# A recommendation tower: a group's table rows from its own ten gathers, written in 128-byte runs

## What was changed

The ids are laid out so that one gather fetches 4 fields of 32 samples, one row of 128 bytes to each of 128 partitions; ten gathers make a group. SyncE waits for those ten, writes the group with three DMAs (the last two are the repeated fields) in runs of 128 bytes, waits for them, and issues the group's loads. TensorE's transposes of x move behind products 0 to 2 and the transposes of the hidden half, and ScalarE's copies follow that order. In the diff NI is 10, TURN 21 and AGAIN 5.

```diff
-    XROWS = TURN + F
+    AGAIN = -(-(TURN - 3) // 4)
+    XROWS = F + 4 * (AGAIN + 1)
+    GATHER, WRITE = 16 * NI, 16 * 3
-        gath = sb("gath", [P, NG, RUN, D])
+        gath = sb("gath", [P, NG, NI, D])
         @block.gpsimd
-            for b in range(NB):
-                if b >= NG:
-                    k = last_granule(b - NG)
-                    pool.wait_ge(s_x[k % NX], written(k))
-                for j in range(RUN):
+            for k in range(NK):
+                if k >= NG:
+                    pool.wait_ge(s_x[(k - NG) % NX], WRITE * ((k - NG) // NX + 1))
+                for i in range(NI):
                     pool.indirect_dma_start(...)
         @block.sync
             for k in range(NK):
-                for b in range(batches_ahead(k - 1), batches_ahead(k)):
-                    write_units(b)
-
-                sp.wait_ge(s_x[k % NX], written(k))
+                rows = xs_d[k, 0:4 * NI, :].rearrange("(i q) (s d) -> (q s) i d", q=4, d=D)
+                more = xs_d[k, F:F + 4 * (AGAIN + 1), :].rearrange("(i q) (s d) -> (q s) i d", q=4, d=D)
+                sp.wait_ge(s_gath[k % NG], GATHER * (k // NG + 1))
+                sp.dma_start(rows, gath[:, k % NG, :, :]).then_inc(s_x[k % NX], 16)
+                sp.dma_start(more[G:P, 0, :], gath[G:P, k % NG, 0, :]).then_inc(s_x[k % NX], 16)
+                sp.dma_start(more[:, 1:1 + AGAIN, :], gath[:, k % NG, 1:1 + AGAIN, :]).then_inc(s_x[k % NX], 16)
+
+                sp.wait_ge(s_x[k % NX], WRITE * (k // NX + 1))
                 if k >= NO:
                     sp.wait_ge(s_z, 2 * NP * (k - NO + 1))
                 for n, (first, step) in enumerate(SHIFTS):
                     sp.dma_start(op[:, k % NO, n, :], plane(k, first, step)).then_inc(s_op[k % NO][n], 16)
...
         @block.scalar
                 if k > 0:
                     copy_hidden(k - 1)
+                if k > 0:
+                    copy_hiddenT(k - 1)
                 if k < NK:
                     place_x(k)
                 if k > 0:
-                    copy_hiddenT(k - 1)
                     copy_pg(k - 1)
         @block.tensor
                 if k < NK:
-                    transpose_x(k)
                     main(k, (0, 1, 2))
                 if k > 0:
                     transpose_hidden(k - 1)
                 if k < NK:
+                    transpose_x(k)
                     main(k, (3, 4))
```

More of the change, by code:

```diff
@@ L1, in build @@
-def build(nc, ctxT, ids, base, table, w1a, w1b, ident, w2, w1fa, w1fb, wt1c, wt1f, bt1, wt2, bt2, wt3, out):
+def build(nc, ctxT, ids, table, w1a, w1b, ident, w2, w1fa, w1fb, wt1c, wt1f, bt1, wt2, bt2, wt3, out):
     from contextlib import ExitStack
@@ L33, in build @@
     TILES = 2 * TH
[L34 to L37, removed]
+    NI = ids.shape[2]
     PL = len(SHIFTS)
@@ L97, in sem @@
             return ctx.enter_context(nc.semaphore(name))
-        ids_sb = sb("ids_sb", [P, RUN, NB], I32)
-        base_sb = sb("base_sb", [P, NB], I32)
+        ids_sb = sb("ids_sb", [P, NK + 1, NI], I32)
         ident_f = sb("ident_f", [P, P])
@@ L171, in _ @@
             pool.wait_ge(s_idx, 1)
-            for b in range(NB):
-                if b >= NG:
-                    k = last_granule(b - NG)
-                    pool.wait_ge(s_x[k % NX], written(k))
-                for j in range(RUN):
+            for k in range(NK):
+                if k >= NG:
+                    pool.wait_ge(s_x[(k - NG) % NX], WRITE * ((k - NG) // NX + 1))
+                for i in range(NI):
                     pool.indirect_dma_start(
-                        out=gath[:, b % NG, j, :], out_offset=None, in_=table,
-                        in_offset=bass.IndirectOffsetOnAxis(ap=ids_sb[:, j, b:b + 1], axis=0)).then_inc(s_gath[b % NG], 16)
+                        out=gath[:, k % NG, i, :], out_offset=None, in_=table,
+                        in_offset=bass.IndirectOffsetOnAxis(ap=ids_sb[:, k, i:i + 1], axis=0)).then_inc(s_gath[k % NG], 16)
         @block.sync
@@ L183, in _ @@
             sp.dma_start(ids_sb[:, :, :], ids).then_inc(s_ids, 16)
-            sp.dma_start(base_sb[:, :], base).then_inc(s_ids, 16)
             def plane(k, first, step):
                 return bass.AP(xs_d.tensor, (k * XROWS + first) * COLS, [[COLS, F], [step * COLS, BLOCKS], [1, COLS]])
[L190 to L199, removed]
-            for k in range(NK):
-                for b in range(batches_ahead(k - 1), batches_ahead(k)):
-                    write_units(b)
-                sp.wait_ge(s_x[k % NX], written(k))
+            for k in range(NK):
+                rows = xs_d[k, 0:4 * NI, :].rearrange("(i q) (s d) -> (q s) i d", q=4, d=D)
[5 more added lines that the diff above has]
+                sp.wait_ge(s_x[k % NX], WRITE * (k // NX + 1))
                 if k >= NO:
@@ L219, in _ @@
         def _(dve):
-            dve.wait_ge(s_ids, 32)
-            nc.vector.tensor_tensor(ids_sb[:, :, :], ids_sb[:, :, :], base_sb[:, :].unsqueeze(1).to_broadcast([P, RUN, NB]),
+            dve.wait_ge(s_ids, 16)
+            nc.vector.tensor_tensor(ids_sb[:, 0:NK, :], ids_sb[:, 0:NK, :], ids_sb[:, NK:NK + 1, :].to_broadcast([P, NK, NI]),
                                     ALU.add).then_inc(s_idx, 1)
@@ L536 @@
     rows = BLOCKS * fields
-    run, lanes = 16, 128
-    padded_fields = 40
+    granule, quads = 32, 4
+    groups = -(-fields // quads)
     padded = np.concatenate([w1[:, :hidden], np.zeros((1, hidden), w1.dtype)])
@@ L559 @@
     starts = np.cumsum([0] + [t.shape[0] for t in tables])
-    field_of = np.arange(padded_fields) % fields
-    idx = ids[:, field_of].reshape(batch // run, run, padded_fields).transpose(0, 2, 1).reshape(-1, lanes, run).transpose(1, 2, 0)
-    base = np.tile(starts[field_of], batch // run).reshape(-1, lanes).T
+    field_of = [f % fields for f in range(groups * quads)]
+    idx = ids[:, field_of].reshape(batch // granule, granule, groups, quads).transpose(3, 1, 0, 2)
+    base = np.repeat(starts[field_of].reshape(groups, quads).T[:, None, None, :], granule, axis=1)
+    idx = np.concatenate([idx, base.astype(idx.dtype)], axis=2)
     arrays = {
         "ctxT": np.asarray(inputs["dense_ctx"]).T,
-        "ids": idx,
-        "base": base.astype(np.int32),
+        "ids": idx.reshape(quads * granule, batch // granule + 1, groups).astype(np.int32),
         "table": np.concatenate(tables),
@@ L583 @@
     out = nc.dram_tensor("out_y", (batch, 1), mybir.dt.float32, kind="ExternalOutput").ap()
-    build(nc, aps["ctxT"], aps["ids"], aps["base"], aps["table"], aps["w1a"], aps["w1b"], aps["ident"], aps["w2"],
+    build(nc, aps["ctxT"], aps["ids"], aps["table"], aps["w1a"], aps["w1b"], aps["ident"], aps["w2"],
           aps["w1fa"], aps["w1fb"], aps["wt1c"], aps["wt1f"], aps["bt1"], aps["wt2"], aps["bt2"], aps["wt3"], out)
```

## The computation

```python
e = jnp.stack([tbl_0[ids[:, 0]], ..., tbl_38[ids[:, 38]]], axis=1)   # 1024 x 39 x 32
def _cin_layer(h0, h, W):          # W as (39, Fi, 128)
    return jnp.einsum('bid,bjd,ijk->bkd', h0, h, W.reshape(F0, Fi, K))
conv1 = _cin_layer(e, e, W1)       # 128 outputs: 64 hidden, 64 final
conv2 = _cin_layer(e, conv1[:, :64, :], W2)
z = sum over d of concat([conv1[:, 64:, :], conv2], axis=1)
h = relu(concat([z, dense_ctx], axis=1) @ W_top1 + b_top1)
h = relu(h @ W_top2 + b_top2)
y = h @ W_top3
```

## The kernel as it stood

| | before |
|---|---|
| time, median of 3 (us) | 521.97 (521.21 to 523.91) |
| profiled execution: time, span (us) | 521.81, 520.0 |
| busy: TensorE, VectorE, ScalarE, GpSimd (us) | 418.3, 291.2, 286.9, 316.8 |
| chain that ended last | GpSimd 45%, TensorE 31%, issue 14%, DMA 5% |
| SyncE's queue (q1): packets, MB, share of 16 engines | 29,458, 89.85, 59.0% |
| SyncE waiting for gathers before it writes | 207.9 us in 20 waits |
| VectorE idle before its products, ended by the planes' DMA | 122.3 us of 179.9 |
| TensorE idle before the transposes of x, ended by the DMA of `xh` | 92.2 us |

### Profiler output for the unedited kernel

How to read it: one execution, slowest core, us unless ns; L and a number is a source line. 1 busy time by engine, 2 the same in 40 slices (tenths; PEclk the granted TensorE clock), 3 DMA queues, 4 the chain that set the end, 5 groups by cost and what they waited for, 6 DMA issues and landing times.

```text
span 520.0 us, 7082 instructions
## 1 busy us (share of the span) xinstructions
PE 418.3 (80%) x2304; PEld 223.2 (43%) x2304; DVE 291.2 (56%) x454; ACT 286.9 (55%) x915; POOL 316.8 (61%) x324
## 2 busy tenths in 40 slices
PE   0005293589797499799999998989999999999967
PEld 0001031234343155355555454545555656565546
DVE  3306516276674785667775756676667575666000
ACT  0002053438387277466676775766777566666652
POOL 4777777777777777777777777777777720000000
PEclk9999676879799699799999999999999999999989
DMA  8364754888876887888878868887788688850000
GB/s 234 73 172 115 207 143 120 221 237 218 220 232 177 244 262 189 232 242 232 257 214 229 237 196 224 245 242 242 204 217 257 172 252 250 230 183 1 1 1 0
DMA packets 41387, 99.12 MB, mean 191 GB/s; under 512 B 9979, under 2 KB 15589, under 8 KB 41222
## 3 DMA queue, kind: packets, MB, share of 16 engines
q1 hardware_dynamic: 29458, 89.85, 59.0%
q0 software_dynamic: 10240, 5.26, 6.8%
q10 hardware_dynamic: 1652, 3.56, 2.6%
HBM read 90.77 MB, written 7.87 MB: 190 GB/s over the span
## 4 chain that ended last, share of the span: by engine, by line
POOL 45%; PE 31%; issue 14%; DMA 5%; ACT 2%; SPq 1%; DVE 0%; ACTq 0%
POOL gath L177 45%; PE bank_H L361 14%; PE bank_C L361 10%; PE bank_G L361 5%; DMA xh<-xs_d 3%; DMA gath<-in_table,ids_sb 1%; PE bank_T L368 1%; ACT gq L260 1%; SPq L209 1%; PE bank_X L376 1%; DMA base_sb<-in_base 1%; ACT pq L260 1%; ACT top L260 0%; SPq L195 0%; SPq L199 0%
## 5 line engine op out<-in xcount | busy, mean ns | idle before, releaser
L237 DVE TENSOR_TENSOR z<-op 117x512 f32<-117x512 f32 x448 | 280.9, 695 | 179.9 <-DMA op<-xs_d 122.3
L177 POOL DMA_INDIRECT gath<-in_table,ids_sb x320 | 316.6, 989 | 102.2 <-issue 97.2
L361 PE MATMUL bank_H<-z,w1s 117*64 117x512 f32 x896 | 228.9, 642 | 0.0
L260 ACT ACTIVATE pq<-bank_G 64x240 f32<-64x240 f32 (+1 forms) x192 | 64.5, 336 | 68.2 <-PE bank_G L361 62.2
L361 PEld LDWEIGHTS bank_H<-z,w1s 117*64 117x64 f32 x896 | 59.1, 144 | 98.0 <-issue 77.0
L376 PE MATMUL bank_X<-ident_f,xh 78*128 78x78 f32 x128 | 16.8, 260 | 92.2 <-DMA xh<-xs_d 92.2
L361 PEld LDWEIGHTS bank_G<-xblk,hx 128*103 128x103 f32 x512 | 67.2, 168 | 52.5 <-issue 46.2
L361 PE MATMUL bank_G<-xblk,hx 128*103 128x156 f32 x512 | 83.6, 306 | 1.6 <-ACT gq L260 0.9
L260 ACT ACTIVATE gq<-bank_G 39x156 f32<-39x156 f32 (+5 forms) x288 | 80.3, 279 | 3.3
L260 ACT ACTIVATE xblk<-bank_X 32x156 f32<-32x156 f32 x256 | 74.3, 290 | 2.2
L260 ACT ACTIVATE hx<-bank_X 128x156 f32<-128x156 f32 x64 | 19.3, 302 | 80.6 <-PE bank_X L376 77.6
(11 more groups left out here) (19 smaller groups left out, 66.0 us busy)
## 6 DMA issues: line engine op xcount, KB each, us to landing
op<-xs_d SPq DMA_DIRECT2D x160, 468.0 KB
gath<-in_table,ids_sb POOLq DMA_INDIRECT x320
xh<-xs_d SPq DMA_DIRECT2D x32, 156.0 KB
xs_d<-gath SPq DMA_DIRECT2D x48, 80.0 KB
xs_d<-gath SPq DMA_DIRECT2D x56, 40.0 KB
w2f<-in_w ACTq DMA_DIRECT2D x1, 1280.0 KB, 9.7
wt_sb<-in_wt ACTq DMA_DIRECT2D x1, 512.0 KB, 11.6
xs_d<-gath SPq DMA_DIRECT2D x8, 64.0 KB
```

Source lines behind the costliest of these rows:

```text
L177: pool.indirect_dma_start(out=gath[:, b % NG, j, :], out_offset=None, in_=table, in_offset=bass.IndirectOffsetOnAxis(ap=ids_sb[:, j, b:b + ...
L237: nc.vector.tensor_tensor(z[:, n, cols], op[:, k % NO, a, cols], op[:, k % NO, b, cols], ALU.mult).then_inc(s_z, 1)
L260: return nc.scalar.activation(dst, src, ACT.Copy)
L361: return nc.tensor.matmul(dst, lhsT, rhs, start=first, stop=last)
```

## Expected

It took each group's loads, write, and start and completion in series to bound the kernel: first load at 23 us, 31 periods of 16.2 us to 525, 14 of loads, some 30 of VectorE, giving 570 us, range 515 to 635.

## Timing with the edit

Run time went up by 9.7%.

The changed kernel takes 575.13 us (569.92 to 581.25, 4 runs) against 522.82 of the kernel before (4 runs): ratio 1.097, 95% interval 1.0886 to 1.1054. By the medians it is 52.3 us slower. The profiled execution took 569.92 us, with a span of 568.1.

The account below looks back on a forecast made before the run.

Parts of the forecast that it names:

- each group's write stands in series with the loads: SyncE's queue: each group pays 11.0 us of loads, the write, and one start and completion, one after another.
- start and completion: Around a group's loads on SyncE's queue: DMA start and completion together cost about 3.2 us.
- The period: One turn of SyncE's loop: 16.2 us a group against 13.1 for the gathers, 31 turns to 525 us.
- The 11.0: A group's loads on DMA: five planes at 2.07 us each and the transposed copy, a third of a plane, 11.0 us.
- The write's own cost: Scratch write of 2,016 pieces of 128 bytes at 13.8 ns of one engine: 1.7 us over 16 engines, taken as 2.
- The ends: Outside the 31 turns: first load at about 23 us; after 525, 14 us of loads and some 30 on VectorE.
- What the change gives: Gather supply: a group's rows exist some 15 to 25 us sooner; by supply alone about 25 us would be won.
- The other side: SyncE's queue: a write passes the loads still draining, supply at 13.1 us decides, 497 us; faster was given 0.20.

## Looking back

### Why the prediction was right

It said 570 us, range 515 to 635, and slower as the likeliest; 575.13 was measured.

**The main cause: each group's write stands in series with the loads.** The prediction said that SyncE issues the write of a group behind the loads of the group before on one queue, waits until it has landed, and only then issues the next loads, so that loads, write and one start and completion add up in each group. The changed kernel's loads come every 16.06 us, and SyncE waits for its own write 164.1 us in 32 waits. With the write put one group ahead of the loads, and nothing else altered, the loads come every 13.93 us and the kernel takes 520.51 us (517.92 in an earlier run) instead of 575.13: all of the 52.3 us by which the change is slower is given back. No run put the write on another queue with its place in the order kept, so what a second queue would do is open.

**The period.** Predicted were 16.2 us: 11.0 for the loads, 3.2 for start and completion, 2 for the write. Measured were 16.06. The trace's records of the packets on SyncE's queue split the 31 turns, on average, into 1.62 us from the issue of the loads to their first data, 12.36 until the last of the loads' data, 1.30 more until the last of the write, and 0.78 until the next loads are issued. So every term is there, in the order that was forecast. That the sum comes within 1% is in part luck: the loads took 1.4 us more than forecast, start and completion together (2.40) 0.8 less, and the write 0.7 less. The 11.0 came from the time between two products, which gave one plane, times five and a third. In that same turn of the kernel before, the loads' data moved from 51.92 to 64.01 us, 12.1 us; the writes issued just ahead of it had moved by 51.18 and did not lengthen it.

The queue was taken to work off a group's write behind the loads that stand in it. The trace bears it out: the large write lands a median 8.8 us after its issue, although the three together landed 3.7 us after the first issue on the empty queue of the first group (19.71 to 23.37), and in all 31 turns the write's data ended behind the loads'. The Trainium skill, "DMA: Bandwidth & Descriptors", section "Queues, rings and completion order", says that each engine consumes a ring's descriptors in order, though they need not finish so; these landings agree.

**The write's own cost.** The prediction took 1.7 us of 16 engines from the gathers' 13.8 ns a row, rounded up to 2. The trace's packet records show 64,512 written pieces of 128 bytes, 2,016 a group, at a mean 13.7 ns, which is 1.72 us of 16 engines a group; with one run per partition the same bytes took 0.86. The price was right, but no run shows why a gathered row and a written piece should cost the same: a gather's packet holds 1,024 bytes, eight rows. The short runs thus take about 0.9 us of all 16 engines a group. DMA share times period says much the same: 0.73 x 16.06 = 11.7 us against 0.69 x 15.48 = 10.7 in the changed order, and 0.86 x 13.93 = 12.0 against 0.84 x 13.10 = 11.0 with the write ahead. In the changed order 0.6 us a turn is seen of it: with long runs alone the kernel took 552.79 us, 22.3 less than 575.13. The same page of the Trainium skill, section "Specifications", puts full rate at 512 bytes and more; the runs here agree that 128 bytes cost more, and show this much.

**The ends.** The first loads were forecast at 23 us, a figure given without its working, and issued at 23.37. From the last issue to the end 44 us were forecast (14 for the loads, 30 behind them); it was 568.1 - 521.09 = 47.0. The 31 periods, forecast as 502 us, took 497.7. These misses nearly cancel as well. The sum is to be set against the span of the profiled execution, 568.1 us, which is the fastest of the four; the median of the times is 575.13.

**What the change gives.** The prediction said that rows come sooner and that by supply alone about 25 us would be won. This shows where the write is taken out of the way: with the write one group ahead and in long runs the loads come every 13.10 us, the pace of ten gathers, and the kernel takes 500.45 us, 22.4 less than before. That run puts the samples down in another order than the reference needs, so it measures the time and no more, and it does not separate the early supply from the moved transposes. In the changed kernel the early supply shows only as a wait that is gone (30.3 us for gathers, in three turns, against 207.9 before), because the next loads wait for the write instead.

**The other side.** The way to a faster time was that a write passes the loads still draining, for 497 us. It didn't, but for a small part: in the turn that starts at 281.45 us, 378 of the write's 2,016 pieces moved before 293, while the loads' data was moving, and the others from 293.5 to 296.46, as the loads ended (295.17). The condition failed; its price is near the 500.45 us of the run in which the write no longer stands in the way.

**The transposes of x.** The prediction gave them no term of their own. With them alone put back in front of the products the kernel took 581.22 us, and its interval overlaps that of the changed kernel. The loads then came every 16.14 us instead of 16.06. While the loads set the pace, TensorE's order decided only for what it waited.

### What to carry to other kernels

A write that a load must see should be issued at least one turn of the loop before that load, even if this holds the load back: here the write waited on its queue for the loads ahead of it, the next loads waited for the write, and one turn's distance was worth 54.6 us of 575.13. When a supply is made earlier, look at what the old slack was hiding, and sum one turn in series: loads, write, start and completion. Check each term against the trace, not only the sum: here three errors of about 1 us cancelled.

### What the runs showed that was not expected

With 128-byte runs the issue of a write itself stands still behind the loads: the second write's issue took a median 4.00 us in the changed kernel (0.64 at the least), and 0.43 us with long runs. With the write one group ahead and in short runs the five loads, which then stand behind it, took 7 us to issue instead of 4.2. This time is counted as issue and not as a wait, so SyncE's waits for the write look smaller with short runs (164.1 us) than with long ones (256.7), in the slower kernel; with the time of the writes' issue added they are 323 and 305. That the number of pieces fills what the queue can hold is an inference; no run varied it alone.

With the write ahead a turn took 13.93 us where 12.5 was expected from 11.0 for the loads and 1.5 for the write. Most of the gap is in the 11.0: in the changed kernel the loads' data takes 12.36 us a turn and the write ends 1.30 behind it, which together is an estimate of 13.66. The DMA share of 0.86 in that run is also nearer to full than it looks. In the 360 us of its middle the loads' packets of 4,096 bytes were most often 13 at once (122 us), and 14 or more for 36 us, so that the loads seem to keep about 13 of the 16 engines busy; the 378 of 2,016 written pieces that moved beside the loads, three sixteenths, fit this. It is an inference: no run spread the loads over more engines.
